# A four-layer block: attention with heads in row tiles of the matmul array, and another order of its steps

### What is the reference?

```python
q = (x @ Wq + bq).reshape(b, n, h, dk).transpose(0, 2, 1, 3)
k = (x @ Wk + bk).reshape(b, n, h, dk).transpose(0, 2, 1, 3)
v = (x @ Wv + bv).reshape(b, n, h, dv).transpose(0, 2, 1, 3)
scores = jnp.einsum('bhqd,bhkd->bhqk', q / jnp.sqrt(jnp.float32(dk)), k)
# half causal: the first 512 queries see the first 512 keys, the others all keys up to their own
scores = jnp.where(half_causal_allowed(n), scores, -jnp.inf)
attn = jax.nn.softmax(scores, axis=-1)
out = jnp.einsum('bhqk,bhkd->bhqd', attn, v).transpose(0, 2, 1, 3).reshape(b, n, h * dv)
return out @ Wo
```

### What was edited?

Each head of a pair keeps its 64 rows and is addressed as one half of the rows of the matmul array. Queries and keys are held once as a high and a low part; a score tile is formed by four matmuls a head (high by high, high by low, low by high, ones by maximum) over 64 rows. One maximum step forms both heads' rows, and one reduction reads both; the rotating buffer of the rough scores becomes one buffer of two banks. Masks are added by four matmuls over 64 rows. The reciprocal is an Ln and an Exp on ScalarE and one refining step on VectorE, and the sums share the PSUM bank of the projections. The order of the steps is another: scores and weighting alternate tile by tile, and the last two weightings of a pair go into the next pair. Cut to its core:

```diff
     PAIR = """
-        score 0 0 0, max 1 4, score 0 0 1
-        score 0 1 0, max 1 5, max 1 6, max 1 7, score 0 1 1, max 1 8, max 1 9, unit 0, sum -1, max 1 10, max 1 11, pv 0 0, pv 0 1
-        score 0 2 0, max 1 12, max 1 13, score 0 2 1, max 1 14, max 1 15, fold, invert -1 0
-        score 0 3 0, score 0 3 1, turn 1, unit 1, pv 0 2, pv 0 3, drain 0
-        score 1 0 0, score 1 0 1
-        score 1 1 0, invert -1 1, scale -1, score 1 1 1, max 0 0, max 0 1, unit 2, sum 0
-        score 1 2 0, max 0 2, max 0 3, score 1 2 1, pv 1 0
-        score 1 3 0, score 1 3 1
-        score 1 4 0, max 0 4, max 0 5, unit 3, score 1 4 1
-        score 1 5 0, max 0 6, max 0 7, pv 1 1, pv 1 2, invert 0 0, pv 1 3, values 0, turn 0, max 1 0, pv 1 4, score 1 5 1
-        score 1 6 0, score 1 6 1, values 1, pv 1 5, max 1 1, max 1 2
-        score 1 7 0, score 1 7 1, pv 1 6, split, invert 0 1, scale 0, pv 1 7, drain 1, max 1 3
+        max 1 6, score 0 0, max 1 7, pv -1 6, score 0 1, pv -1 7, drain -1, fold, unit 0, turn 1
+        score 0 2, unit 1, pv 0 0, score 0 3, pv 0 1, sum -1
+        max 0 0, score 1 0, pv 0 2, score 1 1, max 0 1, pv 0 3, drain 0, invert -1, unit 2
+        max 0 2, score 1 2, pv 1 0, score 1 3, max 0 3, unit 3, pv 1 1, scale -1
+        turn 0, score 1 4, max 1 0, pv 1 2, score 1 5, max 1 1, pv 1 3, sum 0
+        max 1 2, score 1 6, pv 1 4, score 1 7, max 1 3, pv 1 5, split, invert 0, values 0, max 1 4, values 1, max 1 5, scale 0
     """
...
-        qa = sb("a_qa", [P, 2, 2, CTX], F32R)
-        ka = sb("a_ka", [P, 2, 2, CTX], F32R)
-        qb = sb("a_qb", [P, 2, 2, CTX], F32R)
-        kb = sb("a_kb", [P, 2, 2, CTX], F32R)
+        qh = sb("a_qh", [P, 2, CTX], F32R)
+        ql = sb("a_ql", [P, 2, CTX], F32R)
+        kh = sb("a_kh", [P, 2, CTX], F32R)
+        kl = sb("a_kl", [P, 2, CTX], F32R)
+        mx = sb("a_mx", [P, CTX], F32R)
+        onr = sb("a_onr", [P, P], F32R)
...
+            def reciprocals(g, c):
+
+                n = sum_no(g, c)
+                act.wait_ge(pj_done, sum_turn(g, c) + 1)
+                act.activation(inv[:, :], pj[:, :], ACT.Ln).then_inc(logged, 1)
+                act.wait_ge(logged, 2 * n + 1)
+                act.activation(inv[:, :], inv[:, :], ACT.Exp, scale=-1.0).then_inc(logged, 1)
...
+            HEAD = (slice(0, DK), slice(DK, P))
...
+            def hide(dst, mask):
+
+                for part in range(2):
+                    for h, rows in enumerate(HEAD):
+                        m = pe.matmul(dst[:, h, :], mkb[rows, part, :], mkb[rows, 2 + 2 * mask + part, :],
+                                      start=False, stop=part == 1)
+                return m
...
-                m = pe.matmul(pm[:, turn_slot(c, n), 0:width], q, ka[:, slot, h, k * BANK:k * BANK + width],
-                              start=True, stop=k == 0)
+                for h, rows in enumerate(HEAD):
+                    m = pe.matmul(pm[:, h, 0:width], qh[rows, slot, c * BANK + t * P:c * BANK + (t + 1) * P],
+                                  kh[rows, slot, k * BANK:k * BANK + width], start=True, stop=k == 0)
...
-                pe.matmul(dst, ka[:, slot, h, keys], qa[:, slot, h, queries], start=True, stop=False)
-                m = pe.matmul(dst, kb[:, slot, h, keys], qb[:, slot, h, queries], start=False, stop=not diag)
+                for h, rows in enumerate(HEAD):
+                    pe.matmul(ps[:, at, h, lo:BANK], kh[rows, slot, keys], qh[rows, slot, queries], start=True, stop=False)
+                for h, rows in enumerate(HEAD):
+                    pe.matmul(ps[:, at, h, lo:BANK], kh[rows, slot, keys], ql[rows, slot, queries], start=False, stop=False)
+                for h, rows in enumerate(HEAD):
+                    pe.matmul(ps[:, at, h, lo:BANK], kl[rows, slot, keys], qh[rows, slot, queries], start=False, stop=False)
+                for h, rows in enumerate(HEAD):
+                    m = pe.matmul(ps[:, at, h, lo:BANK], onr[rows, :], mx[rows, queries], start=False, stop=not diag)
...
-                dve.tensor_reduce(dst, pm[:, turn_slot(c, n), 0:width], AX.X, ALU.max, negate=True).then_inc(mx_free, 1)
+                dve.tensor_reduce(dst, pm[:, :, 0:width], AX.X, ALU.max, negate=True).then_inc(mx_free, 1)
...
-                piece = rs[:, c % 2, k * BANK // 2:(k + 1) * BANK // 2]
-                dve.reciprocal(piece, piece).then_inc(inverted, 1)
+                n = sum_no(g, c)
+                dve.wait_ge(logged, 2 * n + 2)
+                dve.tensor_tensor(pj[:, :], pj[:, :], inv[:, :], ALU.mult).then_inc(refined, 1)
+                if positive(n - 1):
+                    dve.wait_ge(scaled, n - 1)
+                dve.wait_ge(refined, n + 1)
+                dve.scalar_tensor_tensor(rs[:, c, :], pj[:, :], 2.0, inv[:, :], ALU.subtract, ALU.mult).then_inc(pj_free, 1)
```

More of the change, by code:

```diff
@@ L89, in ahead, with listed, is_job, is_max @@
             kind == "max" and (at[0] == 0 or at[1] < EARLY))
-    def pair_steps(first, last):
-        return [s for s in read(PAIR) if not (last and ahead(*s)) and not (first and s[1:2] == (-1,))]
+    MID = read(PAIR)
+    FIRST = [s for s in MID if s[1:2] != (-1,)]
+    LAST = [s for s in MID if not ahead(*s)]
     START = read("""
-        unit 0, unit 1, max 0 0, max 0 1, unit 2, max 0 2, max 0 3, unit 3, max 0 4, max 0 5
-        values 0, max 0 6, max 0 7, turn 0, values 1, max 1 0, max 1 1, max 1 2, max 1 3
+        unit 0, unit 1, max 0 0, unit 2, max 0 1, unit 3, max 0 2, max 0 3, values 0, turn 0, max 1 0, values 1
+        max 1 1, max 1 2, max 1 3, max 1 4, max 1 5
     """) + [("stage", b) for b in range(1, BATCH)]
-    END = read("sum -1, invert -1 0, invert -1 1, scale -1")
+    END = read("pv -1 6, pv -1 7, drain -1, sum -1, invert -1, scale -1")
+    def listed(g):
+        if not isinstance(g, int):
+            return MID
+        return {-1: START, 0: FIRST, ITERS - 1: LAST, ITERS: END}.get(g, MID)
+    def is_job(step):
+        return step[0] in ("unit", "values", "sum")
+    def is_max(step):
+        return step[0] in ("max", "turn")
+    def turn(what, g, *item):
+        size = lambda steps: sum(map(what, steps))
+        index = [s for s in listed(g) if what(s)].index(item)
+        if isinstance(g, int):
+            return sum(size(listed(k)) for k in range(-1, g)) + index
+        return size(MID) * g + size(START) + size(FIRST) - size(MID) + index
     def first_lo(c, j):
@@ L106, in exp_no, with add_no, sum_turn, positive @@
         return EXPS * g + 4 * c + j
[L108 to L141, removed]
+    def add_no(g, c, j):
+        return ADDS * g + 3 * c + j - 1
     def sum_no(g, c):
         return 2 * g + c
+    def sum_turn(g, c):
+        return turn(is_job, g + 1, "sum", -1) if c else turn(is_job, g, "sum", 0)
     def unit(n):
         return n // 2, n % 2 == 1
+    def positive(value):
+        return not isinstance(value, int) or value > 0
+    assert EXPS % ESLOTS == 0 and EXPS % 2 == 0
     with ExitStack() as ctx:
@@ L213, in attention @@
         po_free = sem("a_po_free")
-        inverted = sem("a_inverted")
+        logged = sem("a_logged")
+        refined = sem("a_refined")
         scaled = sem("a_scaled")
@@ L217, in attention @@
         sent = sem("a_sent")
-        CONSTS = 9
+        CONSTS = 5
         block = ctx.enter_context(nc.Block())
@@ L224, in pairs @@
             steps(-1, 1, START)
[L225 to L229, removed]
+            steps(0, 0, FIRST)
+            steps(1, 1, MID)
+            with engine.Fori(1, ITERS // 2 - 1) as i:
+                for k in range(2):
+                    steps(2 * i + k, k, MID)
+            steps(ITERS - 2, 0, MID)
+            steps(ITERS - 1, 1, LAST)
             steps(ITERS, 0, END)
@@ L244, in load @@
             def load(g, slot):
-                sp.wait_ge(pj_free, JOBS * (g + 1) + 1)
+                sp.wait_ge(pj_free, turn(is_job, g - 1, "values", 1) + 1)
                 at = g + 2
@@ L260, in _ @@
             following.weights(sp)
-            with sp.Fori(0, (ITERS - 2) // 2) as i:
-                for k in (1, 2):
+            load(1, 1)
+            send(0, 1)
+            send(1, 0)
+            with sp.Fori(1, ITERS // 2 - 1) as i:
+                for k in range(2):
                     g = 2 * i + k
-                    load(g, k % 2)
+                    load(g, k)
                     send(g - 1, 1)
                     send(g, 0)
[L267 to L270, removed]
+            following.outputs(sp)
+            for g in (ITERS - 2, ITERS - 1):
+                send(g - 1, 1)
+                send(g, 0)
             send(ITERS - 1, 1)
-            if BATCH == 1:
-                following.outputs(sp)
             for c in range(2):
-                sp.wait_ge(w_in[c], 16 * (ITERS // 2 + 1 - c))
-                sp.wait_ge(xb_in[c], 16 * (ITERS // 2 + 1 - c))
+                sp.wait_ge(w_in[c], 16 * (ITERS // 2))
+                sp.wait_ge(xb_in[c], 16 * (ITERS // 2))
         @block.gpsimd
@@ L298, in add @@
```

(180 more changed lines are left out.)

69 lines of the change are left out of this document (24 added, 45 removed).

### What does the profiler show before the change?

The page is one execution under the profiler, slowest core; times in us unless marked ns, Lnnn a source line. Parts: engine busy times, 40 slices in busy tenths (PEclk is TensorE's granted clock), DMA queues, the critical chain, the costliest instruction groups (busy, mean ns, idle before and its releaser), DMA issues. The chain is left out here.

```text
span 2344.0 us, 30848 instructions
## 1 busy us (share of the span) xinstructions
PE 2069.7 (88%) x9074; PEld 1221.3 (52%) x9074; DVE 1703.2 (73%) x2256; ACT 1188.4 (51%) x1512; POOL 1295.2 (55%) x851
## 2 busy tenths in 40 slices
PE   4999999999999999999997899999488887877757
PEld 2555555555555545454554688887343433433346
DVE  5787878787787877777785354443279998989965
ACT  3757566666666666666663222322446455462231
POOL 1666666666665656566666232222067768595652
PEclk9999999999999999999998899999689999999975
DMA  2210101010101010101011212110333343334311
GB/s 80 86 41 27 40 27 40 27 40 27 40 27 40 27 40 27 45 25 42 27 40 56 81 48 73 58 49 5 118 107 128 135 136 132 129 124 141 122 41 41
DMA packets 49710, 148.82 MB, mean 63 GB/s; under 512 B 6209, under 2 KB 7489, under 8 KB 48257
## 3 DMA queue, kind: packets, MB, share of 16 engines
q1 hardware_dynamic: 49664, 148.27, 18.5%
HBM read 124.92 MB, written 23.33 MB: 63 GB/s over the span
## 5 line engine op out<-in xcount | busy, mean ns | idle before, releaser
L306 POOL TENSOR_TENSOR a_acc<-a_acc,a_e 128x1024 f32<-128x1024 f32 (+3 forms) x256 | 502.8, 1964 | 289.0 <-ACT a_e L373 278.2
L373 ACT ACTIVATE a_e<-a_ps 128x1024 f32<-128x1024 f32 (+3 forms) x384 | 346.1, 919 | 389.0 <-PE a_ps L463 207.4
L1233 POOL TENSOR_TENSOR m_hc<-m_hs,m_cs 128x1024 f32<-128x1024 f32 x128 | 303.1, 2371 | 155.5 <-DVE m_hs L1571 141.5
L478 PE MATMUL a_po<-a_e,a_v 128*64 128x512 f32 (+3 forms) x1536 | 341.6, 556 | 0.3 <-ACT a_e L373 0.3
L462 PE MATMUL a_ps<-a_qa,a_ka 128*128 128x512 f32 (+3 forms) x768 | 319.1, 416 | 7.7 <-DVE a_xl L524 4.4
L552 DVE TENSOR_REDUCE a_part<-a_pm 128x1 f32<-128x512 f32 (+3 forms) x512 | 286.1, 585 | 43.1 <-PE a_pm L437 20.3
L1571 DVE TENSOR_TENSOR_SCAN m_hs<-m_pa,m_px 128x1024 f32<-128x1024 f32 x128 | 292.9, 2288 | 32.6 <-issue 18.4
L437 PE MATMUL a_pm<-a_ka,a_qa 128*128 128x512 f32 (+3 forms) x768 | 285.5, 424 | 28.0 <-DVE a_part L552 14.2
L463 PE MATMUL a_ps<-a_qb,a_kb 128*128 128x512 f32 (+3 forms) x768 | 284.6, 371 | 0.0
L1262 ACT ACTIVATE m_pa<-m_dt,m_av 128x1024 f32<-128x1024 f32 x128 | 143.2, 1119 | 263.9 <-DVE m_hs L1571 263.7
L1456 PE MATMUL m_py<-m_hc,m_idf 128*128 128x512 f32 x512 | 254.1, 621 | 7.1 <-POOL m_hc L1233 6.8
(11 more groups left out here) (196 smaller groups left out, 3618.3 us busy)
## 6 DMA issues: line engine op xcount, KB each, us to landing
m_cs<-readout_rows SPq DMA_DIRECT2D x128, 512.0 KB, 3.6
a_xb<-in_xT SPq DMA_DIRECT2D x33, 512.0 KB, 4.0
attended<-a_ots SPq DMA_DIRECT2D x64, 256.0 KB, 2.1
f_ot<-attended SPq DMA_DIRECT2D x8, 2048.0 KB, 7.9
a_w<-in_wpk SPq DMA_DIRECT2D x33, 257.0 KB, 2.7
a_e<-in_xT SPq DMA_DIRECT2D x4, 512.0 KB, 8.7
f_xt<-in_x_tok SPq DMA_DIRECT2D x8, 256.0 KB, 7.7
f_raw<-in_w_hid SPq DMA_DIRECT2D x2, 1024.0 KB, 8.2
```

Source lines behind the costliest of these rows:

```text
L306: pool.tensor_tensor(acc[:, c, :, lo:BANK], before[:, :, lo:BANK], e[:, slot, :, lo:BANK], ALU.add).then_inc(add_done, 1)
L373: act.activation(e[:, slot, :, lo:BANK], ps[:, s, :, lo:BANK], ACT.Exp).then_inc(s_free, 1)
L478: m = pe.matmul(po[h * DK:(h + 1) * DK, lo:BANK], v[:, slot, j, h * DK:(h + 1) * DK], e[:, exp_no(0, c, j) % ESLOTS, h, lo:BANK], start=(j ...
L1233: pool.tensor_tensor(hc[:, s % HC, :], hs[:, s % HS, :], cs[:, s % CS, :], ALU.mult).then_inc(hc_done, 1)
```

### How long did it take before?

| | before |
|---|---|
| median of 3 runs | 2345.5 us (2344.21 to 2346.14) |
| profiled execution | 2346.03 us, span 2344.0 us |
| TensorE busy | 2069.7 us (88%), 9,074 matmuls |
| VectorE busy | 1703.2 us (73%) |
| ScalarE busy | 1188.4 us (51%) |
| GpSimd busy | 1295.2 us (55%) |
| maximum products, L437 | x768, 285.5 us |
| score products, L462 and L463 | x768 each, 319.1 and 284.6 us |
| weighting products, L478 | x1536, 341.6 us |

### What was expected?

The prediction took TensorE to bound the attention loop. Maxima (2.6 us saved), masks (0.6 us back), switches (+2.2 us) and waits (2 to 5 us against about 2.5) summed to +1.4 us a pair, +45 us: 2390 us, range 2265 to 2480.

### What happened to the run time?

Run time went up by 6.4%.

| | before | after |
|---|---|---|
| median of 3 runs | 2345.5 us | 2492.78 us (2492.52 to 2498.47) |
| ratio | 1 | 1.0638 (95% interval 1.0617 to 1.0658) |
| TensorE busy | 2069.7 us | 2112.6 us |
| VectorE busy | 1703.2 us | 1396.8 us |
| ScalarE busy | 1188.4 us | 939.2 us |

What follows compares the result with a forecast made beforehand.

Steps and rivals of the forecast that it cites:

- TensorE bounds the attention loop: In the attention loop TensorE is busy 389.89 of 400.00 us, so time taken off other engines brings little unless TensorE waited.
- Row tiles overlap: In a score tile, eight matmuls on half the rows take 0.92 us again, if the two heads' halves overlap.
- The switches eat the saving: Tiling changes on TensorE, near 0.18 us each, rise from about 20 to about 32 a pair: +2.2 us.
- TensorE's work nearly stays: TensorE's own work a pair: about 2.6 us saved on maximum products, about 0.6 us back for masks, +2.2 us for switches.
- the maxima: Maximum products on TensorE fall from 24 to 12 slots: about 2.6 us saved a pair.
- the masks: Mask matmuls on TensorE go from 16 to 32: about 0.6 us back a pair.
- Waits of "2 to 5 us": VectorE and TensorE, chained at the end of the new order and at unit 1, wait 2 to 5 us a pair.
- Sum: +1.4 us a pair: All terms of a head pair together: +1.4 us, 32 times, +45 us, giving 2390 us.
- The other side: Waits may shrink to 1 us and switches into row tiles be free: 35.5 us a pair, 2262 us; chance of faster 0.35.

### Why was the prediction wrong?

The forecast was 2390 us, slower by 45 us, with 2265 to 2480 us as the range. The direction was right; the measured 2492.78 us lie outside. The books of one head pair:

| us a pair | before | after | forecast of the difference |
|---|---|---|---|
| TensorE's own work at full clock | 37.5 | 35.4 | +0.2 |
| TensorE idle | 1.0 | 4.95 | +1.2 |
| lost to the halved clock | 0 | 3.4 | 0 |
| a pair | 38.44 | 43.75 | +1.4 |

The forecast's +1.2 of idle time is what its sum of +1.4 leaves; the middle of its 2 to 5 us, less the 2.5 us it saw today, would be +1.0. The measured idle times come from a stretch of 1,088 us (27.5 and 123 us of it). The 35.4 us are those of the same instructions at a granted clock of 1.00, taken from the kernel in which the waiting steps had been moved; the 3.4 us are what then remains. With the inverts alone moved, the order of TensorE's work was that of the changed kernel, and it was busy 36.1 us a pair at a mean clock of 0.98. Its work at full clock is therefore no more than 36.1 us, and the loss to the clock no less than 2.7 us. The 2.75 us that filling the waits with useless matmuls brought back and the 4.8 us that a granted clock of 0.89 would cost at most agree with that.

The main cause is the order in which VectorE inverts the sums. A sum now sits in the PSUM bank that the projections and the values need next, and the invert stood so late in VectorE's queue, behind a maximum, that TensorE stood still for 1.7 and 1.3 us a pair. TensorE's clock then fell to its half: in one pair the granted clock was 0.56 for 3.9 us after the first wait and 0.52 for 7.2 us after the second. With nothing changed but the place of the two inverts in the order the kernel took 2332.0 us instead of 2492.8, which is 0.994 of the kernel before.

The steps of the forecast:

- **"TensorE bounds the attention loop", so relief of the others brings little.** Right: VectorE and ScalarE lost 306 and 249 us of work and the kernel became slower. What counted was when VectorE did its work, not how much.
- **Row tiles overlap, so a score tile still costs 0.92 us.** Right: two 64-row matmuls, one a head, start every 0.23 us, so the four steps of a tile take 0.92. This agrees with the Trainium skill, "TensorEngine Tiling (Array Packing)", Key Properties, by which different tiles can execute in parallel.
- **The switches eat the saving, "TensorE's work nearly stays".** This term was mis-sized: +0.2 us was forecast, and the own work fell by 2.1 us (by 1.4 at least). The price of a switch was right: after the change the first matmul behind a weighting block is followed at 0.34 us instead of 0.23, as before. The Trainium skill, "TensorEngine Tiling (Array Packing)", Key Properties, says that changing the tiling mode drains TensorE; the trace shows the delay, and fits. The count was nearly right too (18 before and 32 after in one pair, 20 and 32 forecast). By the start distances of 20 pairs, the kernel before against the one with the waiting steps moved, the maxima saved 3.2 us instead of 2.6, and all the rest rose by 0.9 us where the switches and masks had been priced at +2.8. Part of the error is the masks, priced at +0.6. Before, each of 16 takes 0.04 us, and 14 of them also make the next matmul 0.08 us late (0.31 us instead of 0.23); afterwards there are eight groups of 0.10 us, and four make the next matmul late. That is 1.8 us a pair against 1.1. What made up the remainder was not settled.
- **Waits of "2 to 5 us" a pair, at the end of the order and at unit 1, the second of four projections, against "about 2.5 today".** Right at the upper end (4.95 us; in the kernel before it was 1.0), and mostly in place: about 3.3 us lie before the two value projections, a maximum and unit 1. The largest single wait, 1.7 us a pair before the third projection (unit 2), was not seen. Even with 5 us of waits the forecast's terms give only about 2432 us.
- **"Sum: +1.4 us a pair".** This is the step that failed: the clock's term was put at nothing. It priced all of TensorE's work at the full clock, because the rows of before showed 1.00, and added the waits as if they cost only their own length. The runs show a second price, 3.4 us a pair, nearly as large as the 3.95 us of idle time that were added. Times 32 it is 109 us. Without it the other rows, -2.1 + 3.95 = +1.85 us a pair, give +59 us less the 13 us gained at the start: about 2392 us. That this is so near the forecast 2390 is luck: the own work came out 2.3 us lower and the waits 2.75 us higher than forecast. So is part of the right direction, which the switches were meant to bring and the waits and the clock brought.
- **The other side, 35.5 us a pair and 2262 us.** Its condition, waits of 1 us, did not occur with this order, but with the waiting steps moved and the weightings taken in twos the same instructions took 35.98 us a pair and 2260.3 us. A switch into row tiles was not free even then: the matmul behind it was followed at 0.34 us.

### What carries over to other kernels?

A wait of TensorE in a kernel that it bounds can have two prices, its length and the slower clock afterwards; here they were of like size. So a chain that ends in TensorE has to be checked for single long gaps, not only for their sum. When a result shares a PSUM bank with the next job, put the steps that free the bank early in the queues of the other engines, ahead of work that nobody waits for yet. Before a rebuilt kernel is judged by its time, look for the wait that can be moved: here the same rebuild was 6.4% slower or 3.7% faster than before by the order of its steps alone.

### What did the runs show of the hardware?

- A single gap of 1.75 us on TensorE was followed, 1.4 us after its end, by matmuls at half speed (0.43 us a step), and the granted clock was back at 1.00 by 766 us, 5.2 us after TensorE took up work again. One gap of 1.05 us a pair, in the kernel with the waiting steps moved, left the clock at 1.00 throughout. With the inverts alone moved, gaps of 0.35 and 1.11 us, 2.8 us apart, came in every pair; the clock was 0.57 in the 4 us around one of them (769 to 773 us) and 1.00 around that of the next pair (807 to 811 us). So the length of a gap alone does not say whether the clock falls; what decides it was not tried.
- Useless matmuls in the gaps kept the clock at 1.00 and made the kernel 3% faster (ratio to before 1.0305 against 1.0638), although 16 matmuls a pair were added.
- Changing between row-tiled and column-tiled work costs as much as between the full array and column tiles: in the kernel after, a block of four weighting matmuls takes 1.01 us from its start to the next start, where a 0.43 us pace makes 0.86, and the starts before and after it are 0.32 and 0.34 us apart instead of 0.23: about 0.35 us a block.
- A 128x8 `tensor_tensor` of VectorE, 0.17 us when GpSimd stood still, took 1.95 us (median of 32) in the kernel with the waiting steps moved and 1.30 us in the one with the weightings in twos. There each of them began during a GpSimd addition of 2.4 us and ended 0.02 to 0.03 us after it. So a step moved out of one wait can fall into another. In the kernel before, the fold was a reduction with one input; it too ran during GpSimd additions and took 0.17 us.
